# Two value projections move into the attention stages, and two residual additions move from the matrix engine to DVE

**Trace summary.** The page is one execution under the profiler, slowest core; times in us unless marked ns, Lnnn a source line. Parts: engine busy times, 40 slices in busy tenths (PEclk is TensorE's granted clock), DMA queues, the critical chain, the costliest instruction groups (busy, mean ns, idle before and its releaser), DMA issues.

```text
span 174.9 us, 4133 instructions; the slowest of 8 cores (173.2 to 174.9 us)
## 1 busy us (share of the span) xinstructions
PE 158.8 (91%) x1597; PEld 125.7 (72%) x1597; DVE 110.3 (63%) x281; ACT 93.0 (53%) x278; POOL 56.9 (33%) x90
## 2 busy tenths in 40 slices
PE   6779889999999999999999999689977999999593
PEld 2374676899978888887786788457744689987462
DVE  6347999713333193979878787897779841002982
ACT  0341898542554455422346654788177944563870
POOL 6024800706103069949012145811275031000000
PEclk9999999999999999999999999999999999999999
DMA  4999999999200000000000000000000000000001
GB/s 126 227 317 319 343 310 365 331 359 319 96 0 4 0 2 4 0 0 4 0 0 0 2 4 0 6 0 4 0 0 4 0 4 0 0 0 4 2 4 60
DMA packets 3037, 14.06 MB, mean 80 GB/s; under 512 B 487, under 2 KB 1097, under 8 KB 2250
## 3 DMA queue, kind: packets, MB, share of 16 engines
q1 hardware_dynamic: 2576, 12.94, 22.7%
q10 hardware_dynamic: 442, 0.86, 1.9%
HBM read 13.53 MB, written 0.26 MB: 79 GB/s over the span
## 4 chain that ended last, share of the span: by engine, by line
PE 69%; DVE 15%; ACT 6%; DMA 5%; issue 3%; POOL 1%; SPq 0%; ACTq 0%; DVEq 0%
PE l_banks L593 8%; PE l_banks L606 8%; PE l_banks L422 7%; PE l_banks L410 6%; DMA l_inT<-in_inT 5%; PE l_banks L438 3%; DVE l_small L1066 3%; PE l_banks L763 2%; PE l_banks L724 2%; ACT l_work L1372 2%; DVE l_small L937 2%; PE l_banks L679 2%; PE l_banks L537 2%; DVE l_small L997 2%; PE l_banks L393 2%
## 5 line engine op out<-in xcount | busy, mean ns | idle before, releaser
L1586 POOL TENSOR_TENSOR l_small<-l_small,scalars 128x1 f32<-128x1 f32 x12 | 6.7, 556 | 29.6 <-DVE l_small L893 29.5
L517 PE MATMUL l_banks<-w_first,l_work 128*128 128x128 f32 x80 | 11.8, 278 | 2.4 <-ACT l_work L1372 1.2
L393 PE MATMUL l_banks<-ones_bf 128*128 128x512 bf16 x31 | 11.0, 457 | 2.8 <-ACT l_work L1372 1.4
L1403 ACT ACTIVATE l_work<-l_banks,vecs 128x128 f32<-128x128 f32 x32 | 9.6, 364 | 6.9 <-PE l_banks L593 6.7
L1334 ACT COPY l_work<-l_banks 128x512 f32<-128x512 f32 x18 | 10.3, 600 | 5.6 <-PE l_banks L728 4.1
L937 DVE TENSOR_REDUCE l_small<-l_work 128x8 f32<-128x512 f32 (+1 forms) x20 | 13.0, 675 | 0.0
L517 PEld LDWEIGHTS l_banks<-w_first,l_work 128*128 128x128 f32 x80 | 9.0, 141 | 5.3 <-ACT l_work L1372 2.0
L1660 POOL TENSOR_TENSOR l_work<-l_work,l_xaS 128x256 f32<-128x256 f32 x8 | 5.4, 681 | 15.4 <-DVE l_work L1119 15.1
L1431 ACT ACTIVATE l_work<-l_banks,l_small 128x128 f32<-128x128 f32 x32 | 8.5, 456 | 3.0 <-DVE l_small L1066 3.0
L422 PE MATMUL l_banks<-l_work,w_b 128*128 128x128 f32 x64 | 8.9, 281 | 0.0
L593 PEld LDWEIGHTS l_banks<-l_xnT,w_d 128*128 128x128 f32 x64 | 7.9, 192 | 0.7 <-ACT l_xnT L1306 0.5
(11 more groups left out here) (268 smaller groups left out, 407.2 us busy)
## 6 DMA issues: line engine op xcount, KB each, us to landing
w_d<-in_w_d SPq DMA_DIRECT2D x1, 3072.0 KB, 36.5
w_m<-in_w_m SPq DMA_DIRECT2D x2, 1024.0 KB, 13.7
w_c<-in_w_c SPq DMA_DIRECT2D x1, 1792.0 KB, 28.4
w_b<-in_w_b SPq DMA_DIRECT2D x1, 1632.0 KB, 18.1
w_kv<-in_w_kv SPq DMA_DIRECT2D x1, 1408.0 KB, 23.6
consts<-in_consts SPq DMA_DIRECT2D x1, 554.0 KB, 20.0
l_inT<-in_inT SPq DMA_DIRECT2D x2, 256.0 KB, 6.3
l_own_in<-in_own SPq DMA_DIRECT2D x2, 256.0 KB, 9.4
```

The lines of the kernel that those rows point to most:

```text
L393: pe.matmul(L.bk.all[:, i * BANK:(i + 1) * BANK].rearrange("p (n k) -> p n k", k=P), ones_bf[:, :], ones_bf[:, :].unsqueeze(1).to_broadcas ...
L517: ins = pe.transpose(t[:, i * P:(i + 1) * P], L.probs[u][:, i * P:(i + 1) * P], ident)
L1403: ins = s.activation(L.hidden[:, m, :], t[:, i * T:(i + 1) * T], ACT.Gelu_apprx_tanh, bias=vec(bias, m))
```

**Starting point.**

| what | before |
|---|---|
| median time of 3 runs | 177.6 us |
| the profiled execution's own time | 176.77 us |
| its span (slowest core; 173.2 to 174.9 us over the cores) | 174.9 us |
| PE busy | 158.8 us (91%) |
| PE weight loads (overlap PE) | 125.7 us (72%) |
| DVE busy | 110.3 us (63%) |
| ACT busy | 93.0 us (53%) |
| POOL busy | 56.9 us (33%) |
| chain that ended last: PE / DVE / ACT / DMA / issue | 69% / 15% / 6% / 5% / 3% |
| granted clock of TensorE | 0.998 to 1.0 on all cores |

**Computes.**

```python
# layer 0: attention over ctx and x together, then
out = gelu(rmsnorm(attn_out) @ mlp_w1 + mlp_b1) @ mlp_w2 + mlp_b2
x = out + residual                                   # sum "l0m"
# layer 1: recurrence, then a gated feed-forward part
x = x + y * g @ Wo.T                                 # sum "wo"
xc = _ln(x, ln2_w, ln2_b)
x = x + rr * (kk @ fWv.T)                            # kk from fWk, rr from fWr
# layer 2: self attention, cross attention, MLP
ctx_ = merge_heads(attention(q, k, v, ltor_mask))    # "self"
k, v = jnp.split(encoder_states @ w_kv + b_kv, 2, axis=-1)
ctx_ = merge_heads(attention(q, k, v, cross_mask))   # "cross"; k and v need only ctx
x = x + mlp_out
# layer 3: attention to the normalized ctx
V = (a @ Wv.T)                                       # "l3"; a = layer norm of ctx
```

**Change tried.** The cross values are made in the self attention, right behind the self values (bank 3). The l3 values are made in the cross attention, behind its scores (bank 0), in both lanes. ACT copies both between its exponentials and its copies of the transposed probabilities. The identity matmuls of "l0m" and "wo" and ACT's two copies are gone. In their place DVE adds the bank to x and takes the statistics from x. The order strings of PE, DVE, ACT and POOL are new, and so are the places and counts of the extra matmuls.

```diff
 BUSY = (
     {
-        "start": 10, "l0 hidden": 1, "proj maa_r": 1, "fk": 1, "self inv": 1, "cross probsT 1": 4, "cross heads": 1, "l3 probsT 1": 1,
+        "start": 10, "l0 normT": 1, "fk": 3, "fv": 2, "cross probsT 0": 2, "m normT": 2, "l3 probsT 1": 1,
     },
     {
-        "l0 probsT 3": 1, "self normT": 2, "cross normT": 1, "cross q": 4, "cross probsT 0": 1, "l3 probsT 0": 2,
+        "l0 probsT 0": 1, "l0 probsT 2": 1, "l0 rows": 1, "l0 inv": 1, "ln2 normT": 1, "fk": 2, "fv": 1, "self probsT 0": 1,
+        "self inv": 2, "l3 v": 2, "l3 scores": 1, "l3 probsT 1": 1, "l3 heads": 1,
     },
 )
...
                 pe_values(pe, L, "self", lambda ct: L.xnT[:, ct, :], W["l2_v"], bank=0)
                 yield
+                pe_busy(pe, L, "cross v", bank=3)
+                pe_values(pe, L, "cross", lambda ct: L.ctxT[:, ct, :], W["l2_v2"], bank=3)
+                yield
+            if tag == "cross":
+                pe_busy(pe, L, "l3 v", bank=0)
+                pe_values(pe, L, "l3", lambda ct: L.ctx_xnT[:, ct, :], W["l3_v"], bank=0)
+                yield
...
-            t = pe_open(pe, L, tag + "m", "rows", takers=2 if tag == "l0" else 1)
-            pe.wait_ge(L.sig["bias"].sem, L.sig["bias"].at(BIAS["m" if tag == "m" else "l0m"]))
-            pe.matmul(t[:, 0:C], ident, L.x, start=True, stop=False)
+            t = pe_open(pe, L, tag + "m", "rows")
+            if tag == "m":
+                pe.wait_ge(L.sig["bias"].sem, L.sig["bias"].at(BIAS["m"]))
+                pe.matmul(t[:, 0:C], ident, L.x, start=True, stop=False)
...
-            t = pe_open(pe, L, "wo", "rows", takers=2)
-            pe_taken(pe, L, "l0m", "rows")
-            pe.matmul(t[:, 0:C], ident, L.x[:, :], start=True, stop=False)
+            t = pe_open(pe, L, "wo", "rows")
...
-            pe_values(pe, L, "cross", ctxT, W["l2_v2"])
-            yield
...
-            else:
-                pe_values(pe, L, "l3", lambda ct: L.ctx_xnT[:, ct, :], W["l3_v"])
-                yield
...
-            if L.i == 0:
-                pe_values(pe, L, "l3", lambda ct: L.ctx_xnT[:, ct, :], W["l3_v"])
-                yield
...
+        def v_added_rows(v, L, key, tag=None):
+
+            if tag is not None:
+                v.wait_ge(L.sig["bias"].sem, L.sig["bias"].at(BIAS[tag]))
+            v.wait_ge(L.bk.full_sem(key), L.bk.full_at(key))
+            v.tensor_tensor(L.x, L.bk.tile(key)[:, 0:C], L.x, ALU.add).then_inc(L.bk.taken_sem(key), 1)
+            v.wait_ge(L.bk.taken_sem(key), L.bk.taken_at(key))
+            v.bn_stats(L.stats, L.x).then_inc(L.own_v.sem, L.own_v.up())
+            v.wait_ge(L.own_v.sem, L.own_v.n)
+            v_moments(v, L, L.stats, L.mv)
+
...
-            v_rows(v, L, ("l0m", "rows"))
-            yield
-            v_norm(v, L, "ln1", ("l0m", "rows"))
+            v_added_rows(v, L, ("l0m", "rows"), "l0m")
+            yield
+            v_norm(v, L, "ln1")
...
-            v_rows(v, L, ("wo", "rows"))
-            yield
-            v_norm(v, L, "ln2", ("wo", "rows"))
+            v_added_rows(v, L, ("wo", "rows"))
+            yield
+            v_norm(v, L, "ln2")
...
             s.activation(L.probs[1], L.probs[1], ACT.Exp).then_inc(sig["probs"].sem, 1)
             yield
+            if tag != "l3":
+                s_values(s, L, "cross" if tag == "self" else "l3")
+                yield
...
-            s_rows(s, L, ("l0m", "rows"))
-            yield
...
-            s_rows(s, L, ("wo", "rows"))
-            yield
-            s_values(s, L, "cross")
-            yield
...
-            if L.i == 1:
-                s_values(s, L, "l3")
-                yield
...
-            if L.i == 0:
-                s_values(s, L, "l3")
-                yield
```

More of the change, by code:

```diff
@@ L98 @@
     "PE": (
-        "0101011100000011100101000000101110100101010001001101010110011100100101111010110000111100001110100011"
-        "0101011011101010010111010010110110000000110110110010111100000010111110010001001010101101101101011001"
-        "10001011101"
+        "0110011111100000010000100000110111101010000010001011010000111111000010001111010011111000111100100100"
+        "1011101111000100111100010101100010010010110011100101101100100001101111010000010111000111110101011000"
+        "01011011101"
     ),
     "DVE": (
-        "0001110000101000011000011101110011111000000011111110000011001101010101010101011010100010101010101101"
-        "00100010101001010101010110101100101110010101100110101"
+        "0011010111000100100000001110111100111000000011101011100011001101010100110101010110100010101001010101"
+        "10100010101001011001010110101100101110010101100110101"
     ),
     "ACT": (
-        "0100010011001000101001101010010100110001011110101100101011011101001000101101010111101001110000010110"
-        "1100010111110000101101010010101101101001010110010101101"
+        "1001100001010000111010010011001010101000010101011011011110101100101001010111100011010000011011101000"
+        "101111100000101111001100110100101101010110001011101"
     ),
-    "POOL": "10100011001000011010100000111111001100110011010001110011",
+    "POOL": "10110000100100010010100100111111001101100011001001110011",
     "SP": "01",
@@ L605, in pe_mlp @@
                 for k in range(2 * piece, 2 * piece + 2):
-                    ins = pe.matmul(t[:, 0:C], L.hidden[:, k, :], w2[:, k, :], start=False, stop=(k == FT - 1))
+                    ins = pe.matmul(t[:, 0:C], L.hidden[:, k, :], w2[:, k, :], start=tag == "l0" and k == 0, stop=(k == FT - 1))
                 if piece == PIECES - 1:
@@ L775, in pe_lane @@
             yield
-            t = pe_open(pe, L, "wo", "rows", takers=2)
-            pe_taken(pe, L, "l0m", "rows")
-            pe.matmul(t[:, 0:C], ident, L.x[:, :], start=True, stop=False)
+            t = pe_open(pe, L, "wo", "rows")
             pe.wait_ge(sig["bt"].sem, sig["bt"].at())
             for k in range(CT):
-                pe.matmul(t[:, 0:C], L.bt[:, k, :], W["wo"][:, k, :], start=False, stop=False)
+                pe.matmul(t[:, 0:C], L.bt[:, k, :], W["wo"][:, k, :], start=k == 0, stop=False)
             yield
```

**Effect.** The kernel needs nearly the same time, 0.48% more.

| | before | changed |
|---|---|---|
| median time (22 runs of each) | 177.16 us | 177.88 us |
| ratio, changed to before | | 1.0048, 95% interval 1.0027 to 1.0069 |
| runs in which the granted clock of a core fell (below 0.995) | 1 of 23 | 16 of 17 |
| core executions with a fallen clock | 1 of 184 | 34 of 136 |
| mean span of the slowest core in those runs | 175.20 us | 175.95 us |

The change made the kernel 0.5% slower. A core whose clock held took 173.85 us before (mean of 183 spans) and 174.07 us changed (102 spans); the 34 changed ones with a fall took 175.44 us. The chip sometimes slows a whole die by several per cent, in either kernel; such runs are left out of the ratio, of the counts and of the spans. The counts of before are those of the 25 runs timed beside four experiments, the counts of the changed kernel those of its own 22 runs.

The account below looks back on a forecast made before the run. It took TensorE's work as the bound from 40 to 60 us, and DVE and ACT in the attention stretches. Terms -1.8 - 1.5 + 0.8 + 0.7 = -1.8 us gave 175.8 us, range 173.6 to 178.4 us.

Parts of the forecast that it names:

- its term for the attentions: Both attention stretches: ACT's copies of values stand between its exponentials and probability copies, where ACT is nearly full; +0.7 us.
- -1.8 us for the identity matmuls: TensorE, two per lane removed: 0.54 us each, 2.2 us in all, of which 1.8 us counted as on the path.
- +0.8 for the additions: DVE, one addition per lane and sum, 0.42 us each, in series ahead of the norm; 0.8 us on the path.
- -1.5 for the moved values: Ahead of the self attention: three value projections leave, 3.3 us; seven more extra matmuls give back 1.8; 1.5 us saved.
- the seven more extra matmuls: At "fk" and "fv", eight extra matmuls where there was one; at 0.26 us each, seven give back 1.8 us.
- The strongest way named to the other side: One lane's chain bounds the pre-self-attention stretch, no gain; copies and additions delay attentions 1 us per lane and stage; 179.5 us.

**Why the prediction was wrong.**

The prediction was 175.8 us, 1% faster; the kernel was 0.5% slower (ratio 1.0048, 1.0027 to 1.0069). Its 177.88 us lay inside the stated range, 173.6 to 178.4, on the other side of no change. At full clock the end came 0.2 us later in place of 1.8 us earlier: its term for the attentions was 0.9 us too small, and layer 0, which it left out, took 0.9 us. On top of that it left out the clock, which is the main cause of the slowdown that was measured.

- **Main cause of the slower time, not in the sum: the clock at the end.** The change also alters the table of extra matmuls, and drops two that stood in layer 3 where TensorE waits for ACT. TensorE's granted clock then fell to 1.2 GHz for about 3 of the last 5 us on one core in four (34 of 136), in 16 of 17 runs, at 1.5 us each; before it fell in 1 of 184. With five extra matmuls put into the changed kernel's gap in layer 3 no clock fell, the slowest core's span was 175.24 us for 175.95, and the ratio was 1.0003 (0.9977 to 1.0029). With the two taken out of the kernel before, its clock fell in 25 of 72 core executions. The prediction counted extra matmuls as work of 0.26 us each and not as what holds the clock.
- **Up to the self attention the sum was right, its terms only together.** It counted -1.8 us for the identity matmuls, +0.8 for the additions and -1.5 for the moved values, -2.5 in all; measured from layer 0's first MLP matmul it was -2.27 us. The additions in place of identity matmuls, counted at 1.0 us net, bring 0.25 us in the old order and 1.92 us in the new one. The moved values and the new order without them bring 0.35 us, and halving the values at their old places brought 0.82 us. What one part is worth depends on the others, so that the agreement of the sum is in part luck. Two prices were also a little high: the four identity matmuls, taken at 0.54 us each, are 1.93 us together and not 2.2, and the seven more extra matmuls, priced by durations that overlap, are 1.5 us by the distance from start to start (0.21 to 0.22 each) and not 1.8.
- **The failed step of the sum: 0.7 us for the attention stretches.** From the self keys to the end the changed kernel took back 1.6 us. The stages themselves do not eat up a gain made ahead of them: with the two residual additions put back on TensorE in the changed kernel, the self keys and the last matmul both came 1.92 us later. So the loss lies in what was changed inside them. The reason given, ACT's copies of the moved values, was only a part: with those copies narrowed to an eighth of their columns the stretch was 0.37 us shorter. TensorE's work on the moved values is free there: with it halved the cross sum came at 108.08 us for 108.07. By the traces, 0.7 us is one DVE operation that waits beside a longer POOL operation (1.48 us for 0.81). That was read and not tried. How the rest divides over the new order stays open: putting lane 1's self queries back ahead of lane 0's self values made the end 0.63 us later.
- **Not in the sum either: layer 0.** The prediction passed over the new order strings. Layer 0, whose computation is untouched, takes 0.9 us longer from the landing of its inputs; with its five extra matmuls left out it takes 0.22 us less, and the rest is put down to the new order because nothing else differs there. So the 1.8 us forecast is gone even without the clock.
- **The strongest way named to the other side** (the stretch ahead of the self attention bound by one lane, so that nothing is gained there, and 1 us lost per lane and stage in the attentions, 179.5 us) did not happen in its first half: that stretch got 2.27 us shorter. The attentions did get longer, by 1.6 us in all.

**What to carry to other kernels.**

When a change touches a table of extra matmuls, read each entry as a guard of the clock, and ask in which wait it stood; the last stage counts most, as a fall there meets nothing that hides it, and on 8 cores the slowest sets the time, so one core in four is almost every run. Compare two traces by marks counted from a common event, stage by stage, at full clock and apart from it, before trusting a ratio. A gain of which only a part reaches the end (here 0.7 of 2.3 us) was not lost by itself: an edit ahead of the attentions alone came through in full (1.92 us at the self keys and at the end), so look for the loss in what else was changed behind the gain. Price matmuls by the distance from start to start.

**What the runs showed of the hardware.**

- The clock fell behind waits of at most 1.22 us (changed kernel, core 1) and 1.52 us (the kernel before without its two extra matmuls, core 5). In the first case TensorE was busy 1.40 of 3 us ahead of the fall (slices of 0.34, 0.43 and 0.63), and the clock held in 102 of 136 core executions of the same program. On core 1 with the gap filled, three such slices read 0.68, 0.62 and 1.00, and it held.
- A mean clock of 0.990 over the span hides about 3 us at half speed, which cost 1.5 us: the mean over a span says too little.
- A DVE operation of 0.412 us took 1.48 us beside a POOL operation of 1.27 us and ended 0.15 us after it, while one of 128x128 from a PSUM bank kept its usual 0.41 us beside POOL.
